# Softmax's exponential behind the transpose, and the subtraction of the row minimum on GpSimd

## The edit

The kept row stays a raw score until it is transposed. GpSimd turns it in place into lowest - row (multiply by -1, add the minimum); TensorE transposes that; and ScalarE takes the exponential of both halves of a step at once as it reads them in PSUM and writes `probs_t`. No other copy of the turned step is left, on VectorE or ScalarE. The splitting of key and query groups 1 to 3 moves from GpSimd to ScalarE (`less_high_keys`) and VectorE (`pack`), at set places between the rows; GpSimd's query spreading stands between its shifts. What GpSimd prepares after that (L297 to L312) follows the loop over all steps. In the last step the exponential is taken half by half, as the copy was.

```diff
-BY_VECTOR = [n for n in range(STEPS - 1) if n % 2 == 1] + [STEPS - 2]
...
+PACK_AFTER = {1: (0, 1), 2: (1, 1), 3: (4, 0)}
+SPREAD_AT = {1: 2, 2: 4, 3: 9}
...
-            for g in range(1, G):
-                pool.wait_ge(kq_copied, g)
-                pool.wait_ge(pool_packed, 2 * (g - 1))
-                keys, queries = kq_full[:, g - 1, 0:S], kq_full[:, g - 1, S:]
-                nc.gpsimd.tensor_scalar(k_minus[:, 1, :], keys, part["k_low"], 1.0, ALU.mult, ALU.mult).then_inc(pool_split, 1)
-                nc.gpsimd.tensor_scalar(q_minus[:, 1, :], queries, part["q_low"], 1.0, ALU.mult, ALU.mult).then_inc(pool_split, 1)
-                pool.wait_ge(pool_split, 2 * g - 1)
-                nc.gpsimd.tensor_tensor(k_pack[:, g, :], keys, k_minus[:, 1, :].bitcast(f32), op=ALU.add).then_inc(pool_packed, 1)
-                pool.wait_ge(pool_split, 2 * g)
-                nc.gpsimd.tensor_tensor(q_pack[:, g, :], queries, q_minus[:, 1, :].bitcast(f32), op=ALU.add).then_inc(pool_packed, 1)
-                pool.wait_ge(pool_packed, 2 * g)
+            def shift(n):
+                for a in range(2):
+                    pool.wait_ge(s_used, PLACE[n, a] + 1)
+                    row = kept[:, n % KEPT, a, :]
+                    nc.gpsimd.tensor_scalar(row, row, -1.0, lowest[:, n, a:a + 1], ALU.mult, ALU.add).then_inc(shifted, 1)
+
+            def spread_queries(g):
+                pool.wait_ge(q_packed, g + 1)
                 pool.wait_ge(q_rows_zeroed, 1)
+                pool.wait_ge(shifted, 2 * SPREAD_AT[g])
                 for i in range(HG):
                     rows = slice(ROWS * i, ROWS * (i + 1))
                     nc.gpsimd.tensor_copy(q_rows[rows, g - 1, i, :], q_pack[rows, g, :].bitcast(f32)).then_inc(q_spread, 1)
                 pool.wait_ge(q_spread, HG * g)
+
+            for n in range(STEPS):
+                for g in SPREAD_AT:
+                    if n == SPREAD_AT[g]:
+                        spread_queries(g)
+                shift(n)
...
-            act.wait_ge(kq_ready, 1)
-            nc.scalar.activation(k_minus[:, 0, :], e_bank[0][:, 0:S], ACT.Identity, scale=part["k_low"]).then_inc(k_split, 1)
-            act.wait_ge(kq_ready, 2)
-            nc.scalar.activation(q_minus[:, 0, :], e_bank[0][:, S:S + OWN], ACT.Identity, scale=part["q_low"]).then_inc(q_split, 1)
-
-            def copy_keys(g):
+            def less_high_keys(g):
+                act.wait_ge(kq_ready, 2 * g + 1)
+                if g >= 2:
+                    act.wait_ge(k_packed, g - 1)
+                nc.scalar.activation(k_minus[:, g % 2, :], e_bank[TILES.index(f"k{g}") % 2][:, 0:S], ACT.Identity, scale=part["k_low"]
+                                     ).then_inc(k_split, 1)
                 act.wait_ge(kq_ready, 2 * g + 2)
-                nc.scalar.copy(kq_full[:, g - 1, :], e_bank[TILES.index(f"k{g}") % 2][:, 0:S + OWN]).then_inc(kq_copied, 1)
+                if g >= 2:
+                    act.wait_ge(q_packed, g - 1)
+                nc.scalar.activation(q_minus[:, g % 2, :], e_bank[TILES.index(f"k{g}") % 2][:, S:S + OWN], ACT.Identity,
+                                     scale=part["q_low"]).then_inc(q_split, 1)
 
             def exponents(n):
-                for a in range(2):
-                    act.wait_ge(s_used, PLACE[n, a] + 1)
-                    row = kept[:, n % KEPT, a, :]
-                    nc.scalar.activation(row, row, ACT.Exp, bias=lowest[:, n, a:a + 1], scale=-1.0).then_inc(exp_done, 1)
-
-            def copy_turned(n):
-                act.wait_ge(turned, n + 1)
                 if n >= TURNED:
                     act.wait_ge(o_ready, VALUES_AT[n - TURNED] + 1)
-                nc.scalar.copy(probs_t[:, n % TURNED, :, :, :].rearrange("p a j q -> p (a j q)"), e_bank[TILES.index(n) % 2][:]
-                               ).then_inc(copied_s, 1)
+                if n < STEPS - 1:
+                    act.wait_ge(turned, n + 1)
+                    nc.scalar.activation(probs_t[:, n % TURNED, :, :, :].rearrange("p a j q -> p (a j q)"), e_bank[TILES.index(n) % 2][:],
+                                         ACT.Exp).then_inc(exp_done, 1)
+                    return
+                for a in range(2):
+                    act.wait_ge(turned if a else half_turned, STEPS if a else 1)
+                    nc.scalar.activation(probs_t[:, n % TURNED, a, :, :].rearrange("p j q -> p (j q)"),
+                                         e_bank[TILES.index(n) % 2][:, a * S:(a + 1) * S], ACT.Exp).then_inc(halves_done, 1)
...
-            copy_keys(1)
+            less_high_keys(0)
+            less_high_keys(1)
+            act.wait_ge(v_ready, 1)
+            act.wait_ge(v_zeroed, 1)
+            nc.scalar.copy(v_ext[:, :, :, 0:HD], p_v[:].rearrange("p (j h d) -> p j h d", j=KT, h=H)).then_inc(v_copied, 1)
             for n in range(STEPS):
+                if n in (0, 2):
+                    less_high_keys(n // 2 + 2)
                 exponents(n)
-                if n == 0:
-                    act.wait_ge(v_ready, 1)
-                    act.wait_ge(v_zeroed, 1)
-                    nc.scalar.copy(v_ext[:, :, :, 0:HD], p_v[:].rearrange("p (j h d) -> p j h d", j=KT, h=H)).then_inc(v_copied, 1)
-                if n in (0, 2):
-                    copy_keys(2 + n // 2)
-                if n and n - 1 not in BY_VECTOR:
-                    copy_turned(n - 1)
                 for g in range(G - 1):
                     if n == LAST_OF[g, QT - 1] + 2:
                         copy_heads(g)
-            act.wait_ge(o_ready, VALUES_AT[STEPS - 1 - TURNED] + 1)
-            for a in range(2):
-                act.wait_ge(turned if a else half_turned, STEPS if a else 1)
-                nc.scalar.copy(probs_t[:, (STEPS - 1) % TURNED, a, :, :].rearrange("p j q -> p (j q)"),
-                               e_bank[TILES.index(STEPS - 1) % 2][:, a * S:(a + 1) * S]).then_inc(halves_copied, 1)
             for t in range(QT):
                 act.wait_ge(o_ready, QT * (G - 1) + t + 1)
                 if t == 0:
...
-            dve.wait_ge(k_split, 1)
-            nc.vector.tensor_tensor(k_pack[:, 0, :], e_bank[0][:, 0:S], k_minus[:, 0, :].bitcast(f32), op=ALU.add).then_inc(k_packed, 1)
-            dve.wait_ge(q_split, 1)
-            nc.vector.tensor_tensor(q_pack[:, 0, :], e_bank[0][:, S:S + OWN], q_minus[:, 0, :].bitcast(f32), op=ALU.add
-                                    ).then_inc(q_packed, 1)
+            def pack(g):
+                e = TILES.index(f"k{g}") % 2
+                dve.wait_ge(k_split, g + 1)
+                nc.vector.tensor_tensor(k_pack[:, g, :], e_bank[e][:, 0:S], k_minus[:, g % 2, :].bitcast(f32), op=ALU.add
+                                        ).then_inc(k_packed, 1)
+                dve.wait_ge(q_split, g + 1)
+                nc.vector.tensor_tensor(q_pack[:, g, :], e_bank[e][:, S:S + OWN], q_minus[:, g % 2, :].bitcast(f32), op=ALU.add
+                                        ).then_inc(q_packed, 1)
+
+            pack(0)
...
-            def copy_turned(n):
-                dve.wait_ge(turned, n + 1)
-                if n >= TURNED:
-                    dve.wait_ge(o_ready, VALUES_AT[n - TURNED] + 1)
-                nc.vector.tensor_copy(probs_t[:, n % TURNED, :, :, :].rearrange("p a j q -> p (a j q)"), e_bank[TILES.index(n) % 2][:]
-                                      ).then_inc(copied_v, 1)
-
-            copies = [n for n in BY_VECTOR]
             for use in RING:
                 if use[0] == "turn":
                     g = use[1]
                     norm(g, range(QT), s_bank[PLACE[use] % RINGS][:, 0:OWN], g + 1, s_used)
                     continue
                 add_rows(*use)
-                if use[1] == 0 and use[0] - 2 in copies:
-                    copy_turned(use[0] - 2)
-            copy_turned(STEPS - 2)
+                for g in PACK_AFTER:
+                    if use == PACK_AFTER[g]:
+                        pack(g)
...
-                if before == "k0":
-                    pe.wait_ge(k_packed, 1)
-                    pe.wait_ge(q_packed, 1)
-                elif isinstance(before, str):
-                    pe.wait_ge(kq_copied, int(before[1]))
-                elif before in BY_VECTOR:
-                    pe.wait_ge(copied_v, copies_before(before, True) + 1)
+                if isinstance(before, str):
+                    pe.wait_ge(k_packed, int(before[1]) + 1)
+                    pe.wait_ge(q_packed, int(before[1]) + 1)
                 elif before is not None:
-                    pe.wait_ge(copied_s, copies_before(before, False) + 1)
+                    pe.wait_ge(exp_done, before + 1)
...
-                pe.wait_ge(exp_done, 2 * n + a + 1)
+                pe.wait_ge(shifted, 2 * n + a + 1)
...
-                        pe.wait_ge(halves_copied, 2)
-                    elif n in BY_VECTOR:
-                        pe.wait_ge(copied_v, copies_before(n, True) + 1)
+                        pe.wait_ge(halves_done, 2)
                     else:
```

(13 more changed lines are left out.)

## The program it belongs to

```python
x = x + _L0_attn_ref(_layernorm(x), ...)
x = x + _L0_ffn_ref(_layernorm(x), ...)

# attention
qkv = jnp.einsum('bsd,ed->bse', x, Wqkv)
logits = jnp.einsum('bihd,bjhd->bhij', q, k) * scale + pos_bias[None]
attn = jax.nn.softmax(logits, axis=-1)
out = jnp.einsum('bhij,bjhd->bihd', attn, v).reshape(B, S, D)
return jnp.einsum('bsd,ed->bse', out, Wout)

# experts: 8 sub-tokens of 16, the best two of 16 experts
w = jax.nn.softmax(logits, axis=-1)
topw, topi = jax.lax.top_k(w, K)
hmid = gelu(jnp.einsum('td,edi->tei', t, W1) + b1)
eo = jnp.einsum('tei,eio->teo', hmid, W2) + b2
```

## Where the time went without the edit

| what | value |
|---|---|
| time, median of 3 runs (lowest to highest) | 95.52 us (95.09 to 96.11) |
| the profiled execution: its time, its span on the slowest core | 95.27 us, 93.1 us |
| busy: TensorE, VectorE, ScalarE, GpSimd | 84.5, 58.1, 57.2, 36.6 us |
| L483 rows with bias and minimum, VectorE, 128x512 x32 | 21.5 us, 689 ns each |
| L368 exponential in SBUF, ScalarE, 128x512 x32 | 21.8 us, 721 ns counted for each |
| L501 copy of a turned step, VectorE, 128x1024 x8 | 9.8 us, 1219 ns each |
| L374 copy of a turned step, ScalarE, 128x1024 x7 | 7.0 us, 999 ns each |
| GpSimd L297, L299, L304, L308, L310, L312, one of each | 0.32, 1.04, 0.31, 1.04, 2.85, 2.38 us (7.9 in all), done by 42.4 us |
| TensorE's 14 warming matmuls (L626) ahead of L813 | end at 62.66 us |

### Profiler output for the unedited kernel

The page is one execution under the profiler, slowest core; times in us unless marked ns, Lnnn a source line. Parts: engine busy times, 40 slices in busy tenths (PEclk is TensorE's granted clock), DMA queues, the critical chain, the costliest instruction groups (busy, mean ns, idle before and its releaser), DMA issues.

```text
span 93.1 us, 1882 instructions; the slowest of 8 cores (89.4 to 93.1 us)
## 1 busy us (share of the span) xinstructions
PE 84.5 (91%) x707; PEld 50.8 (55%) x707; DVE 58.1 (62%) x145; ACT 57.2 (61%) x88; POOL 36.6 (39%) x51
## 2 busy tenths in 40 slices
PE   4994999999999966899989999999989999999960
PEld 1220655565778845687868676548533464345420
DVE  1034406668797792979897952353999596577810
ACT  2321135897897947678779682303999887866410
POOL 7606640989999815992000000032160005050500
PEclk9999999999999999999999999999999999999997
DMA  0910799995994950000000000000000000000001
GB/s 9 265 41 21 103 132 123 277 315 148 380 301 112 310 222 7 7 0 0 0 0 11 0 7 0 0 0 0 0 0 0 0 7 0 0 0 0 0 0 56
DMA packets 3760, 6.64 MB, mean 71 GB/s; under 512 B 308, under 2 KB 1384, under 8 KB 3752
## 3 DMA queue, kind: packets, MB, share of 16 engines
q1 hardware_dynamic: 3568, 6.38, 27.3%
q10 hardware_dynamic: 184, 0.16, 0.7%
HBM read 6.36 MB, written 0.18 MB: 70 GB/s over the span
## 4 chain that ended last, share of the span: by engine, by line
PE 72%; issue 8%; ACT 7%; DVE 5%; POOL 4%; POOLq 0%; DVEq 0%; ACTq 0%
PE e_bank L721 14%; PE s_bank L712 9%; PE s_bank L843 8%; PE m_bank L742 7%; PE e_bank L900 5%; PE e_bank L677 5%; PE e_bank L626 5%; PE e_bank L679 2%; DVE kept L483 2%; ACT hid L436 2%; POOL v_ext L265 2%; PE s_bank L742 2%; PE m_bank L869 2%; PE e_bank L884 2%; PE s_bank L869 1%
## 5 line engine op out<-in xcount | busy, mean ns | idle before, releaser
L483 DVE CUSTOM_DVE_ANT_0 kept<-s_bank,strip 128x512 f32<-128x512 f32 x32 | 21.5, 689 | 8.3 <-PE s_bank L712 7.6
L368 ACT ACTIVATE kept<-kept,lowest 128x512 f32<-128x512 f32 x32 | 21.8, 721 | 7.1 <-DVE lowest L483 6.9
L721 PE MATMUL e_bank<-const_sb,kept 128*128 128x128 f32 x128 | 19.6, 276 | 0.3 <-ACT kept L368 0.3
L436 ACT ACTIVATE hid<-e_bank 128x1024 f32<-128x1024 f32 (+1 forms) x17 | 15.7, 982 | 3.3 <-PE e_bank L900 3.3
L721 PEld LDWEIGHTS e_bank<-const_sb,kept 128*128 128x128 f32 x128 | 15.1, 140 | 4.3 <-issue 2.3
L712 PE MATMUL s_bank<-k_pack,q_rows 128*128 128x512 f32 x24 | 11.6, 484 | 0.0
L626 PE MATMUL e_bank<-zeros 128*128 128x512 bf16 x30 | 10.5, 495 | 1.2 <-DVE zeros L447 1.2
L742 PE MATMUL m_bank<-probs_t,v_ext 128*32 128x128 f32 x224 | 7.9, 276 | 2.1 <-issue 1.4
L501 DVE COPY probs_t<-e_bank 128x1024 f32<-128x1024 f32 x8 | 9.8, 1219 | 0.0
L334 POOL TENSOR_TENSOR weighted<-weighted 128x512 f32<-128x512 f32 x3 | 3.8, 1282 | 14.3 <-DVE weighted L601 14.3
L900 PEld LDWEIGHTS e_bank<-h_pack,w_pack 64*128 64x128 f32 x64 | 4.8, 184 | 6.7 <-ACT hid L436 3.2
(11 more groups left out here) (145 smaller groups left out, 117.4 us busy)
## 6 DMA issues: line engine op xcount, KB each, us to landing
strip<-bias_rows SPq DMA_DIRECT2D x8, 514.0 KB, 12.8
small_sb<-in_small SPq DMA_DIRECT2D x1, 739.5 KB, 17.5
w_raw<-in_w_rows SPq DMA_DIRECT2D x1, 512.0 KB, 16.8
x_all<-in_x_keys SPq DMA_DIRECT2D x1, 256.0 KB, 4.8
fir<-in_fir SPq DMA_DIRECT2D x1, 192.0 KB, 3.1
const_sb<-in_const ACTq DMA_DIRECT2D x1, 138.0 KB, 3.0
wqk_sb<-in_wqk SPq DMA_DIRECT2D x1, 128.0 KB, 4.5
x_all<-in_x_own SPq DMA_DIRECT2D x1, 128.0 KB, 15.9
```

Of the source, the lines that this page charges most:

```text
L368: nc.scalar.activation(row, row, ACT.Exp, bias=lowest[:, n, a:a + 1], scale=-1.0).then_inc(exp_done, 1)
L436: nc.scalar.activation(hid[:, c, 2 * ep:2 * ep + 2, parts, :].rearrange("p e a q -> p a e q"), e_bank[n % 2][:].rearrange("p (a e q) -> p ...
L483: nc.vector.tensor_tensor_reduce(out=kept[:, n % KEPT, a, :], in0=s_bank[r % RINGS][:], in1=strip[:, 2 * p + a, t:t + S], scale=1.0, scala ...
L721: last = nc.tensor.transpose(e_bank[e % 2][:, (a * KT + j) * 128:(a * KT + j + 1) * 128], kept[:, n % KEPT, a, j * 128:(j + 1) * 128], ident)
```

## On the chip

Change in run time: +6.5%.

The kernel after took 101.87 us (median of 4 runs, 101.45 to 102.64) beside 95.81 us for the kernel before (4 runs, 95.09 to 96.32): a ratio of 1.065, 95% interval 1.047 to 1.083. It is slower by about 6 us, where 96.4 was forecast and 98.8 was the end of the range.

The account below looks back on a forecast made before the run. The prediction took TensorE to bound the attention stage and summed 95.5 - 0.5 + 0.3 + 1.4 = 96.7 us. It said 96.4, as the preparations may run faster with VectorE quiet, range 94.6 to 98.8.

Parts of the forecast that it names:

- the last two, 0.7 us: Attention stage: TensorE's waits on VectorE's copy (0.4 us) and ScalarE's exponential (0.3), the most that could come back; 0.5 taken.
- 0.3 for GpSimd: Attention stage: GpSimd's shifts keep up with TensorE, but for perhaps 0.3 us behind a block of query copies.
- The gain in the stage: Attention stage, 15 to 57 us: 0.5 us saved out of at most 0.7 us of TensorE's waits.
- The late preparations: Behind the attention stage: GpSimd's six preparations follow its last shift, so layer norm's power starts late, costing 1.4 us.
- The named way to a shorter time: GpSimd's one-operation form (2.85 us for 1024 columns) is short with VectorE idle and a 1.4 us wait goes: 94.2 us.
- the 1.4 us wait of TensorE that no engine ended: Attention stage: a TensorE wait that no engine released; its going was part of the way to 94.2 us.
- the sum's other terms: The starting 95.5 us, minus 0.5 for the attention stage, plus 0.3 for GpSimd behind query copies.
- The named long tail: Attention stage: GpSimd's multiply-add at the one-operation rate, 1.6 us each, would bind the stage and give about 108 us.

## Review

### Why the prediction was wrong

**The main cause of the loss is an order in ScalarE's queue.** With the change the exponential waits for TensorE's transposes, and the small copy of the summed heads stands right behind it, while TensorE's next instruction needs that copy. TensorE stands still three times for 1.5 us, and in some cores (two of eight in the changed kernel, its slowest two) the clock falls behind the second wait and costs 1.6 us more. With the copy moved ahead of the exponential and nothing else changed, the kernel took 95.16 us beside 94.99 for the kernel before, where the change as it stands took 101.87 beside 95.81. With two smaller losses mended (a key pack of VectorE placed one half too late, expert weights of GpSimd late behind its shifts), the kernel took 93.33 us beside 94.99 with the copy early and 99.89 beside 94.78 with it late.

**"The change leaves its matmuls and transposes as they are, so at most the last two, 0.7 us, come back": this step failed.** It let TensorE's waits only shrink. The prediction took the waits of before (0.4 and 0.3 us that an engine ended) as the most that could change in the attention stage, with 0.3 for GpSimd as the only new one. It counted engine time: GpSimd 1.5 us a step and TensorE 2, and that was right (693 ns a shift, 19 us of idle time left on GpSimd ahead of the shifts). But it didn't go through ScalarE's program to see what each instruction would now wait for, and what stands behind it. The trace of before had what was needed: the first copy of heads started 1.2 us ahead of its use (30.57 and 31.77 us), and the exponential of 1.0 us that now stands in front of it waits for TensorE's last transpose, so that lead could not be counted on. The new waits were 4.5 us for the heads, 1.2 for the key pack on VectorE (one half earlier it gave back 0.9), and 0.5 for GpSimd's shift, where 0.3 had been allowed: 6.2 us in all. The stage from the first score matmul to the end of the sums took 44.95 us on its least core, where it had taken 40.09.

**The gain in the stage was there, and larger than said.** With heads and keys in good order that stage takes 38.98 us on its least core against 40.09 before, 1.1 us less, where 0.5 was forecast, although the 0.5 us wait for GpSimd's shift is still in it. On one core (40.09 and, with the weights mended too, 39.01 us) 0.4 us of the gain is TensorE's idle time and 0.65 its own busy time, which fell from 38.91 to 38.26; what shortened the latter was not followed up.

**The late preparations: right mechanism, less of it here.** The prediction put 1.4 us on GpSimd's constants and expert weights, which now stand behind the last shift. Put late in the kernel before alone, they cost the part from the end of the sums to the second layer norm 1.5 us (5.73 to 7.19), so the term was well sized for the old order of work. In the changed kernel it was 0.6 (6.37). The timeline of its core 1:

```profile
59.13 0.69 POOL L276 TENSOR_SCALAR kept<-kept,lowest 128x512 f32<-128x512 f32 x1 [1.92 <-DVE lowest L481]
...
65.51 2.35 POOL L309 TENSOR_TENSOR w_pack<-w_pack,w_raw 128x1024 fp32r<-128x1024 f32 x1
...
67.12 0.77 DVE L523 TENSOR_SCALAR veps<-mv 128x2 f32<-128x2 f32 x1
```

The last shift ended at 59.82 us, but TensorE was busy with sums of values from 59.00 and began the transposes of that step at 60.01. The input of the second layer norm's power (`veps`) was begun 7.3 us behind the last shift, where it had begun 6.6 us behind the last exponential before (54.40 to 61.01), which hides 0.7 us more of the preparations. VectorE, which no longer copies in the last step, begins its last row 0.7 us ahead of those sums (58.34 us), where it began 0.1 behind them before (52.96 and 52.82); that it is this which lets GpSimd's chain gain is read from the times, not tested. Two readings inside the term are slightly off: 53.6 us, taken as the start of VectorE's last row, is its end (it starts at 52.96), from which the 54.4 for the shift does follow; and 54.4 with 7.9 and six gaps of a tenth is 62.9, not 62.7.

**The price of a gap.** The prediction's sum took a wait of TensorE at its own length. Measured, the kernel's time grew by more: about 5.9 us for the heads' copy where every core lost 5.1, and 2.0 by the medians for the late preparations in the kernel before where every core lost 1.5 (there the interval, 1.5 to 3.4, doesn't exclude 1.5). The metric is the slowest of eight cores, and a lower clock was seen behind the gap in a few of them: 1.6 us more on two cores of the changed kernel, its slowest, and 1.0 us more on three cores with the late preparations. That this makes up the excess is likely, and not shown. The Trainium skill, "TensorE: Matmul & The Clock Gate", section "HAM oscillation — how this bites in real kernels", describes waits of TensorE for a DMA, about 3 to 5 us long in its case, with matmuls at half the clock behind each. The trace agrees in kind (four transposes took 1.06 us in place of 0.60 behind such a wait), but the waits here were of 1.3 to 1.5 us, and the clock fell behind some of them only; where the two differ, what was measured here counts.

**The two ends.** The named way to a shorter time, that the one-operation form would be short with VectorE idle, is out: it took 2.84 us in its new place too, with VectorE busy for 0.7 of it. What was right in it is that this form has no need to be long: with a second operation, times 1.0, it took 1.12. The other half of that way did come: the 1.4 us wait of TensorE that no engine ended is in the list of no core of the changed kernel. It had differed from core to core before (1.4, 1.1, 0.6 and 0.3 us on four, none listed on the other four), and why it went isn't known. With the sum's other terms kept, that way adds up to 93.9 us and not to 94.2. The named long tail, the multiply-add at the slow rate, did not come either: 0.69 us a shift. So 101.87 us came from neither.

### What to carry to other kernels

When an operation moves behind another engine's result, go through the queue of the engine that runs it and ask of each instruction behind it: was its input ready long ago, and who waits for it? A short copy that feeds the bounding engine belongs ahead of an instruction that waits for that same engine. Busy shares can't show this: ScalarE and VectorE were both less busy here, and the kernel was 6.1 us slower.

Count a new gap of the engine that bounds a kernel on many cores at its length at least, and allow for more, since the slowest core decides and the clock fell behind such gaps on some cores here.

### What the runs showed of the hardware

- GpSimd's multiplication of 1024 columns by a column took 2.84 to 2.85 us as one operation, beside a busy VectorE and beside a mostly idle one, and 1.12 us as two (times the column, times 1.0). The subtraction as multiply by -1 and add of a column is as fast as the two multiplications: 693 and 692 ns for 512 columns.
- A VectorE instruction of two columns (`veps`, the variance plus a constant) took up to 1.64 us while GpSimd ran a long addition. The timeline of the kernel before with its preparations late (core 7):

```profile
60.29 2.34 POOL L313 TENSOR_TENSOR w_pack<-w_pack,w_raw 128x1024 fp32r<-128x1024 f32 x1
...
61.04 1.62 DVE L534 TENSOR_SCALAR veps<-mv 128x2 f32<-128x2 f32 x1
```

GpSimd's addition ends at 62.63 us and veps at 62.66. In the kernel after veps took 0.77 us and ended at 67.89, the addition at 67.86; with the addition done 0.9 us before it took 0.17. The Trainium skill, "SBUF — State Buffer", section "Who interferes with whom", says that VectorE and GpSimd share a pair of ports as an exclusive lock, so that whoever comes second waits for the whole instruction, and counts tensor_scalar among the operations that can ask for it. The traces agree for this instruction. It cost nothing here, as the next step needed GpSimd anyway.
- A wait of TensorE of 1.3 to 1.5 us was followed by a stretch at a lower clock (granted 0.50) in some cores and not in others with the same waits: behind the second of three such waits in 5 of 16 cores, behind a single one of 1.3 us in 3 of 8. The stretch cost about 1.6 us in the first case (4.27 against 2.69 us for the same work) and 1.0 in the second. Four cores of kernels without the three waits had a lower clock between 19 and 26 us, early in the attention steps, which took 2.1 to 4.3 us longer there than on the least core, so the waits for the heads are not its only occasion. What makes the difference between the cores stays open.
